# Another order for the 863 steps of a decoder kernel that interleaves four engines

## The chip, the cores and the metric

One Trainium2 chip, eight cores. Every core runs the same program on its own 4 of the 32 sequences, and the cores never talk to each other. The metric is the device time of the slowest core, in microseconds (us), and smaller is better. A core has five engines that run side by side, each through its own list of instructions in a fixed order: PE (TensorE, matrix products), DVE (VectorE), ACT (ScalarE), POOL (GpSimd) and SP (here for transfers alone). An instruction that waits for a semaphore holds back all that stand behind it on its engine.

## What is computed

Three layers, each followed by a layer norm, on x of 32 sequences x 128 tokens x 128 channels. Cut to its core:

```python
x = layernorm(x + mixer(x))                       # residual + norm
x = layernorm(x + cross_attention(x, ctx_1024))
x = layernorm(x + quantised_ffn(x))               # 128 -> 512 -> 128

# mixer: rms norm, causal conv of 4 taps, silu, three projections (dt, v, gate),
#        dt = clip(softplus(dt_raw + bias)), v rotated by rope, decayed cumulative
#        sums in chunks of 32 tokens, mix over 16 heads, times gate, projection,
#        residual inside as well
# cross attention, 16 heads of 8 channels, 128 queries x 128 keys:
scores = (q @ k.T) / sqrt(8)
top = the 32 largest scores of each query         # the rest is set to -inf
out = softmax(scores over top) @ v @ Wo + bo
```

The inputs are float32. The costly part is the choice of the 32 largest of 128 scores for each of 4 x 16 x 128 queries of a core.

## The kernel before

The attention of a core is cut into 32 **units** of two heads of one sequence (unit u is sequence u // 8). A unit passes these steps, each named `step.u`:

- `scores.u` (PE) makes 2 x 128 scores of 128 queries in ps_scores, and `scores_copy.u` (ACT, L1085) brings them to sc_sb.
- `highs.u` and `lows.u` (DVE, L899) compare the first 64 keys with the last 64 and write the larger and the smaller ones to `split`, for two units at a time (so they stand at even u, and wait for the copy of unit u + 1).
- `top.n` (DVE, L866 MAX8 and L886 MATCH_REPLACE8) is a round that finds the next 8 largest of both heads: rounds 4u to 4u + 3 belong to unit u. Rounds 0 and 1 read 64 columns, rounds 2 and 3 read 128. The fourth has no replacement, save in the last unit.
- `gaps.u` (POOL, L787) subtracts the 32nd largest, `turn_gaps.u` (PE, L1734) turns the result into ps_rank, `signs.u` (ACT, L1342 and L1344) makes two masks of it, `rank.u` (PE) counts ties in ps_rank, and `barred.u` (ACT, L1351) marks what is left out. ps_rank is one bank, so `turn_gaps.u+1` waits for `barred.u`: this is the **rank loop**.
- `falls.u` (POOL, L797) subtracts the largest, `weigh.u` and `bar_rest.u` (PE) bring it and the mark into ps_probsT, `exps.u` (ACT, L1368) takes the exponential, and `times_v.u` (PE) multiplies with the values.

`falls.u` waits for `bar_rest.u-2`, since its buffer has two places. The mixer runs in three groups (sequence 0, sequence 1, sequences 2 and 3), and the steps behind the attention in three others (sequences 0 and 1, 2, 3). Units 8 to 15 need the mixer of group 1, units 16 to 31 that of group 2: its chain ends in `x1.g`, `x1_turn.g`, `x1T_copy.g`, `project_q.g` and `q_copy.g`. Behind the attention of an output group f come `normalise` (POOL, L804), `on_turn.f` (PE, L1816), `oT_copy.f`, `attn_out.f`, a norm, then `xq_turn.f`, `xqT_copy.f`, `hidden.f`, rounding, `ffn_out.f`, `out_sum.f`, `out_rstd.f` and `out.f`. `warm.n` and `idle.n` are products into a bank that nobody reads; they keep PE running.

All engines read one list, ORDER, from top to bottom, and each takes the steps that have a part on it:

```python
            for step, n in ORDER:
                run(step, n)
```

So the list sets the order on each engine and nothing else: what waits for what stands in the steps. `top_round` waits at its first round for its unit's `highs`, and `halves` for the copied scores:

```python
                v.wait_ge(q["scores_copied"], which[-1])
```

Of the kernel before, what the change touches and what calls it, by code (L numbers as in the profile page):

```python
# [95 lines left out]
def head_masks():  # L96
# [18 lines left out]
    vin.0 squares.1 decay.0 gate_exp.0 chunk_cum.0 ctx_turn.1 decays.0 gate_cap.0 mk.0 chunk_decay.0 setup_mix.0
    warm.7 state.0 chunk_exps.0 rms.1 seed.0 mk_copy.0 carry_cum.0 xs.1 carry.0 gate_sigmoid.0 raw_start.0
    setup_wo.0 squares.2 mix.0 xs_turn.1 warm.8 gated.0 rms.2 project_out.0 first_raw.0 xn.1 k_copy_high.0
    mixer_sum.0 warm.9 clip_xn.1 conv.1 mixer_rstd.0 ctxT_copy.1 first_scores.0 mixer_offset.0 project_v.0 xs.2 x1.0
    project_kv.1 top.0 conv_exp.1 x1_turn.0 xs_turn.2 conv_cap.1 x1T_copy.0 falls.0 top.1 xn.2 project_q.0 clip_xn.2
# [5 lines left out]
    decays.1 scores.7 chunk_decay.1 highs.4 gate_exp.1 idle.1 k_copy_low.1 state.1 silu.2 turn_gaps.1 top.16
    v_attn_copy.1 scores_copy.7 falls.1 project_dt.2 top.13 chunk_exps.1 signs.1 ctx_turn.2 idle.2 seed.1 gate_cap.1
    bar_rest.0 rank.1 carry_cum.1 top.11 carry.1 exps.0 top.14 idle.3 dt_exp.2 barred.1 gaps.2 mix.1 gate_sigmoid.1
    top.15 turn_gaps.2 lows.4 weigh.1 mx_copy.1 ctxT_copy.2 highs.6 times_v.0 gated.1 signs.2 top.20 dt_cap.2
    bar_rest.1 mixer_residual.1 project_out.1 falls.2 top.17 exps.1 rank.2 idle.4 mixer_sum.1 gaps.3 top.24 barred.2
    mixer_mean.1 turn_gaps.3 top.28 weigh.2 mixer_spread.1 project_kv.2 mixer_rstd.1 top.18 softplus.2  # L130
    mixer_offset.1 bar_rest.2 idle.5 x1.1 lows.6 signs.3 top.19 x1_turn.1 rank.3 top.29 gaps.4 x1T_copy.1 exps.2
    project_q.1 top.21 falls.3 barred.3 q_copy.1 cum.2 quantise_w1.0 weigh.3 turn_gaps.4 top.22 scores.8
    scores_copy.8 top.25 signs.4 scores.9 cap_cum.2 top.23 rank.4 quantise_bias.0 top.26 scores_copy.9
    project_values.2 k_copy_low.2 bar_rest.3 scores.10 highs.8 gaps.5 times_v.1 top.30 barred.4 falls.4 times_v.2
    scores_copy.10 v_copy.2 idle.6 top.32 decay.2 turn_gaps.5 scores.11 exps.3 idle.7 signs.5 top.27 idle.8 weigh.4
    top.31 gaps.6 scores_copy.11 chunk_cum.2 rank.5 project_gate.2 falls.5 highs.10 bar_rest.4 barred.5 top.36
    exps.4 rope.2 turn_gaps.6 k_copy_high.2 weigh.5 top.40 bar_rest.5 scores.12 top.44 exps.5 signs.6 top.33 rank.6
    v_attn_copy.2 vin.2 lows.8 idle.9 gate_exp.2 idle.10 lows.10 decays.2 idle.11 gaps.7 top.34 project_vT.0
    scores_copy.12 idle.12 falls.6 barred.6 scores.13 top.35 vT_copy.0 gate_cap.2 turn_gaps.7 times_v.3 state.2
    falls.7 weigh.6 top.37 gaps.8 bar_rest.6 mixer_residual.2 signs.7 top.45 chunk_decay.2 rank.7 scores_copy.13  # L140
    falls.8 top.38 chunk_exps.2 exps.6 seed.2 barred.7 gate_sigmoid.2 carry_cum.2 turn_gaps.8 top.41 scores.14
    carry.2 weigh.7 signs.8 top.39 bar_rest.7 top.42 scores_copy.14 gaps.9 mix.2 exps.7 rank.8 times_v.4 top.46
    mx_copy.2 weigh.8 barred.8 gated.2 top.43 turn_gaps.9 bar_rest.8 scores.15 highs.12 gaps.10 signs.9 times_v.5
    top.47 project_out.2 top.48 gaps.11 exps.8 rank.9 scores_copy.15 fold.0 top.52 falls.9 barred.9 mixer_sum.2
# [1818 lines left out]
```

## Time and profile before

| | us |
|---|---|
| median of 3 runs | 134.67 (134.51 to 134.71) |
| the profiled execution | 134.88 |
| its span on the slowest core (core 5) | 133.2 |
| spans of the eight cores | 131.3 to 133.2 |
| busy PE, DVE, ACT, POOL | 116.0, 114.2, 109.9, 78.3 |

The span runs from the first to the last instruction of the program; 1.7 us of the profiled execution lie around it. TensorE's granted clock is 1.00 in all cores. Times in the rows are counted from the span's start on core 5. "[0.47 <-ACT sc_sb L1085]" behind a row means that its engine was idle for 0.47 us before it and that an ACT instruction that writes sc_sb ended the wait. A row of two instructions (x2) gives the start of the first and the time to the end of the last. On an engine the next instruction starts some 0.1 us before the former ends in the record, so sums go by the distance of starts.

### The profile page before, as it was taken

How to read it: one execution, taken by the hardware profiler on the slowest of the kernel's cores; microseconds unless marked ns; L12 is line 12 of the kernel's file. 1: busy time of each engine (PE TensorE's matmuls, PEld its weight loads, DVE VectorE, ACT ScalarE, POOL GpSimd, SP SyncE). 2: the span in 40 equal slices, each digit the busy share in tenths (PEclk: the TensorE clock that was granted, in tenths of full speed). 3: DMA queues.
4: the chain of work that ended last, by engine and by line, in shares of the span. 5: the costliest groups of instructions: out<-in, count | busy, mean ns of one | idle time of the engine just before them, and what ended most of it. 6: DMA issues, size and time to landing. Idle time of an engine off the chain costs nothing.

```text
span 133.2 us, 3317 instructions; the slowest of 8 cores (131.3 to 133.2 us)
## 1 busy us (share of the span) xinstructions
PE 116.0 (87%) x791; PEld 89.4 (67%) x791; DVE 114.2 (86%) x728; ACT 109.9 (83%) x361; POOL 78.3 (59%) x179
## 2 busy tenths in 40 slices
PE   5799998697897989698999999998899788898687
PEld 3468777364765848486786698685788665877465
DVE  5436678999999899999999999999999999983441
ACT  3266989998899989878999879799989989999552
POOL 7753464498668998776528863448474766522100
DMA  3791000000000000000000000000000000010001
GB/s 68 172 298 60 0 5 7 0 0 0 0 2 5 0 0 2 0 2 0 5 0 0 2 7 0 2 0 2 0 5 0 0 2 0 3 39 5 0 0 39
DMA packets 3068, 2.45 MB, mean 18 GB/s; under 512 B 229, under 2 KB 2794, under 8 KB 3050
## 3 DMA queue, kind: packets, MB, share of 16 engines
q1 hardware_dynamic: 2906, 2.18, 6.1%
q8 instruction: 6, 0.10, 0.3%
q14 instruction: 12, 0.10, 0.2%
q10 hardware_dynamic: 144, 0.07, 0.2%
HBM read 1.99 MB, written 0.26 MB: 17 GB/s over the span
## 4 chain that ended last, share of the span: by engine, by line
PE 50%; ACT 20%; DVE 10%; issue 9%; POOL 8%; DMA 2%; ACTq 0%; POOLq 0%
PE ps_probsT L1502 9%; PE ps_ctx L1502 9%; PE ps_scores L1502 8%; PE ps_rank L1502 7%; PE ps_rank L1734 5%; PE ps_d L1502 4%; PE ps_b L1502 3%; ACT barredT L1351 3%; PE ps_e L1502 2%; DVE split L886 2%; DVE top L866 2%; DMA x_sb<-in_x 2%; ACT signT L1342 2%; DVE split L899 2%; POOL gap L787 1%
## 5 line engine op out<-in xcount | busy, mean ns | idle before, releaser
L866 DVE MAX8 top<-split 128x8 f32<-128x64 f32 (+1 forms) x240 | 47.7, 248 | 0.0
L886 DVE MATCH_REPLACE8 split<-top,split 128x64 f32<-128x64 f32 (+1 forms) x180 | 40.3, 232 | 0.0
L787 POOL TENSOR_TENSOR gap<-sc_sb,top 128x256 f32<-128x256 f32 x31 | 20.5, 665 | 13.7 <-DVE top L866 13.3
L1502 PE MATMUL ps_scores<-kmaskT,qT 128*128 128x256 f32 x62 | 19.9, 402 | 3.0 <-ACT sc_sb L1085 2.5
L797 POOL TENSOR_TENSOR fall<-sc_sb,top 128x256 f32<-128x256 f32 x31 | 19.4, 631 | 5.0 <-PE ps_probsT L1502 3.5
L1502 PE MATMUL ps_probsT<-ident_sb,fall 128*128 128x128 f32 x124 | 20.0, 284 | 0.3
L1502 PEld LDWEIGHTS ps_probsT<-ident_sb,fall 128*128 128x128 f32 x124 | 16.5, 191 | 1.6 <-issue 1.0
L1502 PEld LDWEIGHTS ps_ctx<-vaug,prT 128*128 128x128 f32 x120 | 15.6, 192 | 0.6 <-ACT prT L1368 0.2
L1734 PE MATMUL ps_rank<-ident_sb,gap 128*128 128x128 f32 x62 | 12.6, 285 | 3.9 <-ACT barredT L1351 2.6
L1351 ACT ACTIVATE barredT<-ps_rank,cst 128x256 bf16<-128x256 f32 x31 | 14.7, 474 | 1.2 <-PE ps_rank L1502 0.7
L1502 PE MATMUL ps_ctx<-vaug,prT 128*128 128x9 f32 x120 | 15.1, 242 | 0.0
L899 DVE TENSOR_TENSOR split<-sc_sb 128x256 f32<-128x256 f32 (+1 forms) x32 | 14.1, 470 | 0.9 <-ACT sc_sb L1085 0.9
L886 DVE MATCH_VALUE_LOAD split<-top,split 128x8 f32 x180 | 14.6, 81 | 0.0
L1342 ACT ACTIVATE signT<-ps_rank 128x256 bf16<-128x256 f32 x31 | 11.9, 383 | 2.6 <-PE ps_rank L1734 2.3
L1344 ACT ACTIVATE nonzeroT<-signT 128x256 bf16<-128x256 bf16 x31 | 12.9, 417 | 1.0
L1502 PEld LDWEIGHTS ps_scores<-kmaskT,qT 128*128 128x128 f32 x62 | 9.4, 190 | 6.5 <-ACT sc_sb L1085 4.0
L1085 ACT ACTIVATE sc_sb<-ps_scores 128x256 f32<-128x256 f32 x31 | 11.7, 379 | 1.3 <-PE ps_scores L1502 0.8
L1368 ACT ACTIVATE prT<-ps_probsT 128x256 f32<-128x256 f32 x31 | 11.7, 377 | 0.9 <-PE ps_probsT L1502 0.7
L1734 PEld LDWEIGHTS ps_rank<-ident_sb,gap 128*128 128x128 f32 x62 | 7.0, 145 | 7.5 <-issue 4.0
L1502 PE MATMUL ps_rank<-nonzeroT,by_nonzero 128*128 128x256 bf16 x31 | 8.6, 277 | 1.4 <-ACT nonzeroT L1344 1.2
L1502 PE MATMUL ps_ctx<-half 128*128 128x256 bf16 x56 | 9.5, 273 | 0.0
L1502 PE MATMUL ps_d<-half 128*128 128x256 bf16 x39 | 8.4, 356 | 1.0 <-POOL half L619 1.0
(335 smaller groups left out, 250.2 us busy)
## 6 DMA issues: line engine op xcount, KB each, us to landing
w_sb<-in_w SPq DMA_DIRECT2D x2, 256.0 KB
wts<-in_weights SPq DMA_DIRECT2D x2, 192.0 KB, 5.0
win_sb<-in_in_proj_w SPq DMA_DIRECT2D x1, 256.0 KB, 5.0
cst<-in_late SPq DMA_DIRECT2D x1, 204.5 KB, 5.1
x_sb<-in_x SPq DMA_DIRECT2D x1, 192.0 KB, 6.7
ctx_sb<-in_ctx SPq DMA_DIRECT2D x1, 192.0 KB, 6.8
out<-out_sb SPq DMA_DIRECT2D x1, 128.0 KB, 1.9
out<-out_sb SPq DMA_DIRECT2D x2, 64.0 KB, 1.6
```

Of the source, the lines that this page charges most:

```text
L787: g_.tensor_tensor(gap[:, u % MARKS, :, :], sc_sb[:, s, :, :], top[:, s, :, TOPK - 1:TOPK].broadcast_to([P, HG, S]), ALU.subtract)\
L797: g_.tensor_tensor(fall[:, u % MARKS, :, :], sc_sb[:, s, :, :], top[:, s, :, 0:1].broadcast_to([P, HG, S]), ALU.subtract)\
L866: ins = v.max(top[:, s, j, 8 * r:8 * r + 8], left(j))
L886: ins = v.match_replace(after(j), top[:, s, j, 8 * r:8 * r + 8], left(j), TAKEN)
L899: v.tensor_tensor(split[:, p:p + n, :, at], sc_sb[:, s:s + n, :, 0:HALF], sc_sb[:, s:s + n, :, HALF:S], op).then_inc(q[made], 1)
L1085: return a.activation(out_, in_, ACT.Identity, bias=bias, scale=scale)
L1342: a.activation(signT[:, n, :], ps_rank[:, GAP_AT], ACT.Sign).then_inc(q["signs_made"], 1)
L1344: a.activation(nonzeroT[:, n, :], signT[:, n, :], ACT.Square).then_inc(q["nonzero_made"], 1)
L1351: a.activation(barredT[:, u % MARKS, :], ps_rank[:, RANK_AT], ACT.Relu, bias=rank_from)\
L1368: ins = a.activation(out_, in_, ACT.Exp, scale=SCALE)
L1502: return t.matmul(out_, lhsT, rhs, start=start, stop=stop)
L1734: ins = t.transpose(ps_rank[:, token(j)], gap[:, u % MARKS, j, :], ident)
```

## The change

The list ORDER is replaced by another one from a planner that reckons with longer TensorE times. It has the same steps, the same number of `idle` and `warm` products, and no step is altered. Each engine does the same up to the first scores: DVE until 26 us, ACT, PE and POOL until 18 to 19 us. Of the list:

```diff
-    q_copy.0 top.2 scores.1 conv.2 top.3 scores_copy.1 gaps.0 conv_sigmoid.1 highs.1 scores.2 lows.1 top.4
-    v_attn_copy.0 turn_gaps.0 conv_exp.2 silu.1 top.5 project_dt.1 project_values.1 scores_copy.2 top.6 dt_exp.1
...
+    q_copy.0 clip_xn.2 top.2 scores.1 conv.2 top.3 scores_copy.1 gaps.0 conv_sigmoid.1 highs.1 lows.1 scores.2 top.4
+    silu.1 conv_exp.2 falls.1 top.5 project_dt.1 project_values.1 scores_copy.2 top.6 dt_exp.1 scores.3 v_copy.1
```

**Place one: DVE before and at the comparison for units 10 and 11.** Here cdr is the chunk sum of group 2, the first L899 row ahead of it (in the new list) is the `highs` of units 8 and 9. The list before:

```order
L899 TENSOR_TENSOR split<-sc_sb 128x4x64
L866 MAX top<-split 128x8 x2
L886 MATCH_REPLACE split<-top,split 128x128 x2
L866 MAX top<-split 128x8 x2
L886 MATCH_REPLACE split<-top,split 128x64 x2
L866 MAX top<-split 128x8 x4
L968 SCALAR_TENSOR_TENSOR cdr<-keepc,cc 128x7
L899 TENSOR_TENSOR split<-sc_sb 128x4x64
```

and the new one:

```order
L899 TENSOR_TENSOR split<-sc_sb 128x4x64
L968 SCALAR_TENSOR_TENSOR cdr<-keepc,cc 128x7
L899 TENSOR_TENSOR split<-sc_sb 128x4x64
L866 MAX top<-split 128x8 x2
L886 MATCH_REPLACE split<-top,split 128x64 x2
L866 MAX top<-split 128x8 x6
L886 MATCH_REPLACE split<-top,split 128x64 x2
L899 TENSOR_TENSOR split<-sc_sb 128x4x64 x2
```

The `highs` of units 10 and 11 (the last L899 of both pieces) now has `lows` of units 8 and 9 and one more round (`top.36`) ahead of it; its own `lows` follows it at once.

**Place two: PE around the turn of sequence 2's attention output** (L1816, which waits for POOL's `normalise.2`), at units 24 to 26. Before:

```order
L1734 MATMUL ps_rank<-ident_sb,gap 128x128 x2
L1502 MATMUL ps_probsT<-ident_sb,fall 128x128 x2
L1502 MATMUL ps_probsT<-barredT,bar 128x256
L1502 MATMUL ps_b<-x1h,ident_sb 128x128
L1816 MATMUL ps_c<-ident_sb,on 128x128
L1502 MATMUL ps_rank<-signT,by_sign 128x256
L1502 MATMUL ps_rank<-nonzeroT,by_nonzero 128x256
L1502 MATMUL ps_ctx<-vaug,prT 128x9 x2
L1734 MATMUL ps_rank<-ident_sb,gap 128x128 x2
```

and now:

```order
L1734 MATMUL ps_rank<-ident_sb,gap 128x128 x2
L1502 MATMUL ps_probsT<-ident_sb,fall 128x128 x2
L1502 MATMUL ps_probsT<-barredT,bar 128x256
L1502 MATMUL ps_rank<-signT,by_sign 128x256
L1502 MATMUL ps_rank<-nonzeroT,by_nonzero 128x256
L1502 MATMUL ps_probsT<-ident_sb,fall 128x128 x2
L1734 MATMUL ps_rank<-ident_sb,gap 128x128 x2
L1816 MATMUL ps_c<-ident_sb,on 128x128
L1502 MATMUL ps_ctx<-vaug,prT 128x9 x2
```

The rank products of unit 25 and the turned gaps of unit 26 moved from behind L1816 to ahead of it. On POOL, `gaps.26` moved ahead of `normalise.2`, and `gaps.27` ahead of `falls.26` and `falls.27`, where it stood behind both.

**Place three: the end of PE's list**, from the last turn for the feed-forward part (`xq_turn.2`, L1852 into ps_d). ps_c is output group 1 here and ps_d group 2. Before:

```order
L1852 MATMUL ps_d<-ident_sb,q2 128x128
L1502 MATMUL ps_rank<-half 128x256 x3
L1502 MATMUL ps_c<-x2,ident1024 128x128
L1502 MATMUL ps_c<-biasq,ident16 128x128
L1502 MATMUL ps_scores<-pick,biasq 128x512
L1502 MATMUL ps_scores<-xqT,w1T 128x128 x4
L1502 MATMUL ps_d<-x2,ident1024 128x128
L1502 MATMUL ps_d<-biasq,ident16 128x128
L1502 MATMUL ps_c<-w2T,hq 128x128 x4
L1502 MATMUL ps_d<-w2T,hq 128x128 x4
```

and now:

```order
L1852 MATMUL ps_d<-ident_sb,q2 128x128
L1502 MATMUL ps_ctx<-half 128x256 x6
L1502 MATMUL ps_scores<-pick,biasq 128x512
L1502 MATMUL ps_scores<-xqT,w1T 128x128 x4
L1502 MATMUL ps_c<-w2T,hq 128x128 x4
L1502 MATMUL ps_d<-x2,ident1024 128x128
L1502 MATMUL ps_d<-biasq,ident16 128x128
L1502 MATMUL ps_d<-w2T,hq 128x128 x4
```

`ffn_out.1` (ps_c<-w2T,hq) moved ahead of `ffn_residual.2` (the two rows into ps_d), and `ffn_residual.1` left this place for one ahead of L1852, with six idle products in its stead.

## Rows read from the trace of the kernel before

**Rows 1.** Windows: stretch, its length, busy PE, PEld, DVE, ACT, POOL, then PEclk.
```profile
20.00:40.00 20.00, 16.46 (x100) 12.44 (x100) 19.32 (x133) 18.06 (x61) 13.59 (x31) 1.00 0.01 2
60.00:80.00 20.00, 19.01 (x138) 15.07 (x137) 20.00 (x142) 17.69 (x58) 12.41 (x22) 1.00 0.01 2
100.00:115.00 15.00, 12.58 (x103) 10.18 (x102) 15.00 (x110) 13.94 (x49) 9.42 (x18) 1.00 0.00 1
```

**Rows 2.** Waits of DVE from 18 to 120 us: total, times, longest.
```profile
DVE split L899 <- ACT sc_sb L1085: 0.9, 2, 0.5
...
DVE carr L968 <- POOL seeds L580: 0.2, 1, 0.2
```

**Rows 3.** Timeline of DVE: the comparisons for units 1, 4-5, 10-11 and 16-17.
```profile
21.90 0.58 DVE L899 TENSOR_TENSOR split<-sc_sb 128x128 f32<-128x128 f32 x2 [0.46 <-ACT sc_sb L1085]
...
29.14 0.43 DVE L899 TENSOR_TENSOR split<-sc_sb 128x256 f32<-128x256 f32 x1
...
46.56 1.04 DVE L899 TENSOR_TENSOR split<-sc_sb 128x256 f32<-128x256 f32 x1 [0.47 <-ACT sc_sb L1085]
...
71.18 0.75 DVE L899 TENSOR_TENSOR split<-sc_sb 128x256 f32<-128x256 f32 x2
```

**Rows 4.** Timeline of ACT: copies of units 1, 5 and 17, and `q_copy.2`.
```profile
21.48 0.38 ACT L1085 ACTIVATE sc_sb<-ps_scores 128x256 f32<-128x256 f32 x1
...
27.37 0.38 ACT L1085 ACTIVATE sc_sb<-ps_scores 128x256 f32<-128x256 f32 x1
...
67.55 1.92 ACT L1085 ACTIVATE qT<-ps_d,vec 32x256 f32<-32x256 f32 x4
...
70.67 0.38 ACT L1085 ACTIVATE sc_sb<-ps_scores 128x256 f32<-128x256 f32 x1
```

**Rows 5.** The page's costliest groups: count, busy us, mean ns, idle before.
```profile
L866 DVE MAX8 top<-split 128x8 f32<-128x64 f32 (+1 forms) x240 | 47.7, 248 | 0.0
...
L899 DVE TENSOR_TENSOR split<-sc_sb 128x256 f32<-128x256 f32 (+1 forms) x32 | 14.1, 470 | 0.9 <-ACT sc_sb L1085 0.9
```

**Rows 6.** Timeline of POOL: beside the comparison of 46.56, and at units 25 to 27.
```profile
46.59 0.73 POOL L530 TENSOR_TENSOR ra<-v_sb,cst 128x256 f32<-128x256 f32 x1
...
105.70 0.91 POOL L804 TENSOR_TENSOR on<-ctxo,rden 128x128 f32<-128x128 f32 x1 [0.46 <-ACT rden L1386]
...
109.02 0.61 POOL L797 TENSOR_TENSOR fall<-sc_sb,top 128x256 f32<-128x256 f32 x1 [1.27 <-PE ps_probsT L1502]
109.60 0.61 POOL L787 TENSOR_TENSOR gap<-sc_sb,top 128x256 f32<-128x256 f32 x1
```

**Rows 7.** Timeline of PE at unit 25: L1816 and the next gaps.
```profile
106.67 0.33 PE L1816 MATMUL ps_c<-ident_sb,on 128*128 128x128 f32 x1 [0.95 <-POOL on L804]
...
107.91 0.41 PE L1734 MATMUL ps_rank<-ident_sb,gap 128*128 128x128 f32 x2 [0.35 <-ACT barredT L1351]
```

**Rows 8.** Timelines of ACT and DVE behind the last round of the last unit.
```profile
119.17 0.29 DVE L886 MATCH_REPLACE8 rest<-top,rest 128x128 f32<-128x128 f32 x1
...
121.38 0.17 DVE L1039 RECIPROCAL last_rden<-sums 128x2 f32<-128x2 f32 x1 [0.75 <-ACT top_exps L1329]
```

**Rows 9.** Timelines of ACT, PE and DVE: the end of both last output groups.
```profile
126.46 0.71 ACT L1445 ACTIVATE hq<-hu,minus_magic 128x512 bf16<-128x512 f32 x1
...
127.24 0.44 PE L1502 MATMUL ps_d<-x,ident 128*128 128x128 f32 x2
...
127.77 0.40 PE L1502 MATMUL ps_c<-w2T,hq 128*128 128x128 bf16 x4
...
129.73 0.20 ACT L1118 ACTIVATE rs<-lnv 128x1 f32<-128x1 f32 x1
129.84 0.28 ACT L1116 ACTIVATE lnv<-mv,eps_sb 128x1 f32<-128x1 f32 x1
...
129.42 0.18 DVE L995 BATCH_NORM_AGGREGATE mv<-bst 128x2 f32<-128x6 f32 x1
...
130.39 0.41 DVE L1004 TENSOR_SCALAR out_sb<-ps_d,mv,rs 128x128 f32<-128x128 f32 x1 [0.78 <-ACT rs L1118]
```

More of the change, by code:

```diff
@@ L115 @@
[L115 to L119, printed above, removed]
@@ L125 @@
[L125 to L129, printed above, removed]
@@ L130 @@
[L130 to L144, printed above, removed]
@@ new lines @@
+    silu.1 conv_exp.2 falls.1 top.5 project_dt.1 project_values.1 scores_copy.2 top.6 dt_exp.1 scores.3 v_copy.1
+    dt_cap.1 project_kv.1 softplus.1 top.7 rope.1 scores_copy.3 cum.1 k_copy_low.1 scores.4 highs.2 project_gate.1
+    lows.2 turn_gaps.0 scores_copy.4 cap_cum.1 top.8 signs.0 decay.1 top.9 vin.1 gate_exp.1 decays.1 conv_cap.2
+    mixer_residual.1 top.12 k_copy_high.1 scores.5 gate_cap.1 weigh.0 top.10 gaps.1 scores_copy.5 conv_sigmoid.2
+    scores.6 chunk_cum.1 highs.4 idle.0 chunk_decay.1 idle.1 state.1 scores_copy.6 rank.0 chunk_exps.1 top.16
@@ new lines @@
+    gate_sigmoid.1 seed.1 silu.2 barred.0 lows.4 v_attn_copy.1 carry_cum.1 top.13 turn_gaps.1 carry.1 scores.7
+    signs.1 idle.2 top.14 ctx_turn.2 bar_rest.0 mix.1 scores_copy.7 rank.1 falls.2 top.11 project_dt.2 exps.0
+    barred.1 idle.3 top.15 gaps.2 weigh.1 mx_copy.1 top.20 dt_exp.2 bar_rest.1 gaps.3 turn_gaps.2 highs.6 exps.1
+    gated.1 signs.2 top.17 project_out.1 top.24 rank.2 ctxT_copy.2 times_v.0 mixer_sum.1 barred.2 top.28
+    mixer_mean.1 weigh.2 mixer_spread.1 dt_cap.2 top.18 bar_rest.2 turn_gaps.3 mixer_rstd.1 project_kv.2 signs.3
@@ new lines @@
+    mixer_offset.1 top.29 falls.3 x1.1 top.21 quantise_w1.0 exps.2 x1_turn.1 rank.3 top.19 weigh.3 x1T_copy.1
+    softplus.2 top.22 project_q.1 barred.3 times_v.1 q_copy.1 times_v.2 lows.6 gaps.4 cum.2 scores.8 falls.4
+    turn_gaps.4 top.25 scores_copy.8 residual.0 signs.4 top.23 scores.9 cap_cum.2 idle.4 top.26 bar_rest.3 decay.2
+    rank.4 scores_copy.9 project_values.2 k_copy_low.2 gaps.5 top.30 scores.10 exps.3 highs.8 barred.4
+    scores_copy.10 chunk_cum.2 turn_gaps.5 v_attn_copy.2 idle.5 chunk_decay.2 lows.8 v_copy.2 weigh.4 top.32 falls.5
@@ new lines @@
+    scores.11 signs.5 bar_rest.4 top.27 rank.5 exps.4 top.31 gaps.6 scores_copy.11 top.36 barred.5 scores.12 rope.2
+    k_copy_high.2 turn_gaps.6 highs.10 weigh.5 lows.10 bar_rest.5 scores_copy.12 top.40 project_vT.0 signs.6
+    project_gate.2 top.44 scores.13 chunk_exps.2 decays.2 rank.6 times_v.3 top.33 vin.2 scores_copy.13 times_v.4
+    barred.6 top.34 gaps.7 gate_exp.2 scores.14 exps.5 falls.6 vT_copy.0 turn_gaps.7 top.37 idle.6 gate_cap.2
+    weigh.6 top.35 state.2 bar_rest.6 gaps.8 signs.7 top.45 rank.7 seed.2 exps.6 falls.7 mixer_residual.2
@@ L188 @@
+    hidden.2 clip_hidden.2 ffn_out.1 ffn_residual.2 out_sum.1 out_mean.1 ffn_out.2 out_spread.1 warm.11 out_sum.2
+    out_rstd.1 out_rstd.2 out_offset.1 out.1 out.2 warm.12 warm.13
     """.split())]
```

100 lines of the change are left out of this document (52 added, 48 removed).

## The prediction

> **What bounds the kernel now.** I read the windows first, then the waits of DVE, then single rows where a wait ends, since a new order can only win back waits. From 60 to 80 us DVE is busy for 20.00 of 20 us, from 20 to 40 for 19.32, from 100 to 115 for 15.00 of 15 [rows 1]. ACT follows with 17.69, 18.06 and 13.94. PE shows 19.01, 16.46 and 12.58, but its share overlaps and holds idle products. TensorE's granted clock is 1.00 in all three stretches, its upper level of 2.4 GHz, so the clock is no term. Between 18 and 120 us, the first scores' own wait aside, DVE waits for two things only: twice for copied scores, 0.9 us together, and once for `seed.1`, 0.2 us [rows 2]. The former are 0.46 us at the comparison for unit 1 and 0.47 us at that for units 10 and 11 [rows 3]. Since no step changes, DVE keeps all its work: **in this long middle the order can give back at most 0.46 + 0.20 + 0.47 = 1.13 us** of waits, and can lose without such a bound. Behind the last round of unit 31, at 119.17 + 0.29 = 119.46 us [rows 8], a serial tail of some 11.3 us follows to DVE's last instruction at 130.39 + 0.41 [rows 9], where single waits count.
>
> **The DVE waits in the middle.** I follow DVE, as the full engine, and ask at each wait how much work stands ahead of it on either side now.
>
> Unit 1: the copy of unit 1 ends at 21.48 + 0.38 = 21.86 [rows 4], DVE takes it at 21.90 [rows 3]. Ahead of it ACT now also has `v_attn_copy.0`, one instruction, while PE has lost `project_kv.1` ahead of `x1_turn.0`, so that the chain x1, turn, copy, `project_q.0` starts a little sooner. The instruction fills idle time that ACT had between links of this chain. Bounds: a loss of 0.38 (a whole instruction of ACT as in [rows 4]) to a gain of 0.3; I take 0.05, since an instruction more and a product less nearly cancel.
>
> `seed.1`: POOL ran `falls.1` directly ahead of it. That step moved up by ten places on POOL, where POOL waits for ACT anyway. DVE also does `lows.4` before it comes to the scan that waits, 0.75 / 2 = 0.38 us [rows 3]. Wait gone: 0.20. If instead `cap_cum.1`, which moved behind three instructions of `rope.1`, makes the chain late, it stays: 0.
>
> Units 10 and 11 (place one of the change): DVE has more ahead: `lows.8`, 0.38 us, and the round `top.36` with two MAX8 at 47.7 / 240 = 0.20 us [rows 5] and two replacements, which I take at about as much in this narrow form: 0.8. Together 1.0 to 1.2. ACT has `v_attn_copy.2` and `exps.4` more ahead of the copy of unit 11, 2 x 0.38 at the most [rows 4], some 0.55 to 0.75. DVE arrives 0.25 sooner for the two gains above. So the wait becomes 0.47 - 1.1 + 0.65 + 0.25 = 0.27, and 0.1 with the smaller price of ACT. I take a gain of 0.25, between 0 and 0.47.
>
> **Together 0.5 us, between -0.4 and 1.13.**
>
> **The hand-over to group 2.** The comparison for units 16 and 17 starts at 71.18 [rows 3], the copy that it needs ends at 70.67 + 0.38 = 71.05 [rows 4]: only 0.13 us of slack. The new order puts `top.63` (two MAX8, 0.40 us) behind it, and DVE is 0.5 ahead from above, so DVE comes 0.9 us sooner and would wait 0.9 - 0.13 = 0.77 us if the copy stayed where it is. Against that stands that the chain to `q_copy.2` (67.55, [rows 4]) is now less held up: `chunk_decay.2` has left its place behind `gaps.8` on POOL for one ahead of `falls.5`, `mixer_mean.2` stands ahead of `gaps.11` and no longer behind two more steps, and PE does `mix.2`, `project_out.2` and `x1_turn.2` with two to four fewer steps ahead. Several POOL instructions of 0.61 us each [rows 6] leave the chain's path; two are enough. ACT has as much ahead of the copy as before, but waits inside this chain that can close. I take 0 loss here; the bound is 0.77 and becomes the first rival.
>
> Unit 5 is the other place where a copy comes later: it ended at 27.37 + 0.38 = 27.75 [rows 4], 1.39 us ahead of DVE's 29.14 [rows 3]. Ahead of it stand `k_copy_low.1`, two instructions, and `decays.1` and `gate_exp.1`, three, while `conv_sigmoid.2` left, two: a net of three, 1.1 us at 0.38 [rows 4]. So 0.25 us are left, enough. The later comparisons have DVE and ACT shifted by less than they were apart.
>
> **DVE's own time.** DVE's time is not quite fixed. The comparison at 46.56 took 1.04 us [rows 3] where its like at 29.14 took 0.43, and POOL began a two-input instruction of 0.73 us at 46.59 [rows 6]. The 32 comparisons have a mean of 470 ns [rows 5]; over 430 that makes 32 x 0.04 = 1.3 us of such stretching in all, more where one meets a long POOL instruction. The new order removes these meetings or makes others. At the same place `highs` and `lows` of units 10 and 11 now follow each other while POOL still has its three `rope.2` instructions to do, and `highs.14` and `lows.22` moved. Nothing says that there will be fewer: I take 0, with 0.6 either way.
>
> The row shows a comparison that more than doubles beside POOL. The Trainium skill, "SBUF — State Buffer", section "SBUF: two separate sides", says that a Vector instruction with two SBUF inputs and a GpSimd instruction that reads SBUF exclude each other for a whole instruction. By that rule a pair of comparisons among back-to-back POOL instructions pays twice; by the row alone it pays once.
>
> **The end of the attention.** DVE's last round ends at 119.46, yet its reciprocal starts at 121.38 after a wait of 0.75 for ACT [rows 8]: here ACT and the rank loop lag behind. Two causes lie at units 25 to 27. PE stood 0.95 us at L1816 for POOL's `normalise.2` (105.70 + 0.91), with `rank.25` behind it, and the next turned gaps then waited 0.35 for `barred.25` [rows 6, 7]. And POOL stood 1.27 us at `falls.27` with `gaps.27` behind it until 109.60 [rows 6]. The new order puts `rank.25` ahead of L1816 and `gaps.27` ahead of `falls.27` (place two), so the loop gains most of a microsecond there. What then comes last is DVE itself and the ACT work behind `exps.29`, which is the same set of steps. So the gain that arrives is between 0 and the wait of 0.75; since ACT was full and only short waits were left, I take 0.15.
>
> **The tail.** Place three: `ffn_out.1` had to wait behind `ffn_residual.2` from 127.24 to 127.77 though its input was ready at 126.46 + 0.71 = 127.17 [rows 9]. It now starts 0.53 sooner. `out_rstd.1` then ends at 129.93 - 0.53 = 129.40, and `out_rstd.2` no longer queues behind it on ACT: it started at 129.84, while its input was there at 129.42 + 0.18 = 129.60. With 0.05 to get going that is 129.65, a gain of 0.19; `out.2` and the store follow. The six idle products instead of three and `ffn_residual.1` ahead of `hidden.2` cost about the same. I take 0.2, between 0 and 0.3.
>
> **Sum.** 0.5 + 0 + 0 + 0.15 + 0.2 = 0.85 us. The profiled execution took 134.88, so 134.03; the median of the runs is 0.21 below it, so 133.8.
>
> **Rivals.** (1) *ACT takes back what DVE gains.* The copy of unit 17 ends at 71.05 as before. DVE then waits 0.77 at the comparison for units 16 and 17: 0.5 - 0.77 = -0.27 for the middle (it starts 0.1 sooner, but owes `top.63`), and with 0.35 from the end 134.67 + 0.27 - 0.35 = 134.6. For it: ACT has 17.69 of 20 us busy [rows 1] and nothing less ahead of this copy; against it, the steps that left the chain. (2) *Slower: group 2 is late.* The same place, but the chain to `q_copy.2` gets another pair of masks between its links on ACT, 2 x 0.38 us, so that the copy ends at 71.8. DVE, due at 71.18 - 0.40 = 70.8 in its old pace, starts 1.0 late, and every unit behind it shifts: 134.67 + 1.0 - 0.35 = 135.3. It decides from the point where the copy ends later than 70.8 + 0.35 = 71.1. (3) *Meetings with POOL.* At units 10 and 11 `highs` and the `lows` right behind it each meet an instruction of `rope.2` and stretch by 1.04 - 0.43 = 0.6 us [rows 3], once more than before: 133.8 + 0.6 = 134.4. For it: `rope.2` is three instructions of 0.73 us in a row [rows 6] and starts at the same time relative to DVE; against it: POOL may as well be the one that waits. The Trainium skill's "SBUF — State Buffer" (same section) would have it so. (4) *Everything closes*: 1.13 + 0.4 + 0.3 = 1.8 us, 132.9.
>
> **Numbers.** My forecast, with the spread of its terms (133.2 to 134.3): 0.62. Rival 1 0.12, rival 2 0.10, rival 3 0.08, rival 4 0.04, slower in a way that I don't see 0.04. A measurement of this kernel can tell about 0.2%, 0.27 us, from no change. Rival 1 is no change, rival 3 lies just beyond that edge: faster 0.71 (the forecast, rival 4, most of rival 3), within 0.2% 0.15, slower 0.14. The range leaves out rival 2 and most of rival 4: 133.1 to 134.7.
>
> **What would show it.** Right: no wait of DVE for copied scores over 0.3 us, the comparison for units 16 and 17 starting by 70.4 without a wait, the last round's end by 119.0, DVE's reciprocal within 1.8 us of it, no 0.95 at L1816, and `out_rstd.2` starting within 0.1 of its input. Wrong: a new DVE wait at units 4, 16 or 18, comparisons whose mean is over 0.49 us, or a gap between the last round and the reciprocal that grew.

## The result

| | before | changed | ratio, 95% interval |
|---|---|---|---|
| median in us | 134.75 | 133.89 | 0.9922 (0.9904 to 0.994) |
| the same two kernels in a second group of runs | 135.1 | 133.96 | 0.9913 (0.9889 to 0.9936) |
| the profiled execution | 134.88 | 134.30 | |
| its span on the slowest core | 133.2 (core 5) | 132.5 (core 2) | |

The changed kernel is faster by 0.78%, 1.05 us. The ratio leaves out the few executions in a slower state (one of 20 before, two of 20 changed), which the medians still hold, so the medians are only 0.86 us apart. The forecast was 133.8, a gain of 0.87 us. The size is right and two of its parts are not, as the profile shows at once.

The cores reach their first scores at different times, between 16.1 and 18.1 us in these two traces. So I cut each trace at three instants of DVE on one core: start of the first scores (L961), end of the last round, end of the last instruction.

| | first scores | last round ends | last instruction ends | between 1 and 2 | between 2 and 3 |
|---|---|---|---|---|---|
| before, core 5 | 17.70 | 119.46 | 130.80 | 101.76 | 11.34 |
| changed, core 2 | 18.06 | 119.76 | 130.18 | 101.70 | 10.42 |

Of 0.98 us, 0.06 come from the long middle and 0.92 from behind the last round. The means of all eight cores say the same: 101.63 and 101.65 us for the middle, so nothing was won there, and 11.34 and 10.44 behind it. The prediction had 0.5 and 0.35.

### The profile page after: what moved, and what is told of

It reads as the page before. It is cut to its first block, busy times and chain, and to the rows that moved or that the text cites. A ratio compares the mean times of both kernels' runs of the same rounds, so it can differ in the third digit from the quotient of the medians.

```text
span 132.5 us, 3317 instructions; the slowest of 8 cores (130.6 to 132.5 us)
## 1 busy us (share of the span) xinstructions
PE 115.6 (87%) x791; PEld 90.5 (68%) x791; DVE 114.4 (86%) x728; ACT 109.5 (83%) x361; POOL 78.8 (59%) x179
## 4 chain that ended last, share of the span: by engine, by line
DVE 44%; PE 20%; ACT 16%; issue 9%; POOL 5%; DMA 4%; SPq 1%; ACTq 0%; DVEq 0%; POOLq 0%
DVE top L866 19%; DVE split L886 17%; DVE split L899 5%; DMA wts<-in_weights 4%; PE ps_rank L1502 4%; PE ps_probsT L1502 3%; PE ps_scores L1502 2%; PE ps_b L1502 2%; PE ps_d L1502 2%; POOL gap L787 2%; ACT barredT L1351 2%; PE ps_ctx L1502 2%; PE ps_rank L1734 2%; ACT signT L1342 1%; ACT prT L1368 1%
## 5 line engine op out<-in xcount | busy, mean ns | idle before, releaser
L787 POOL TENSOR_TENSOR gap<-sc_sb,top 128x256 f32<-128x256 f32 x31 | 21.0, 680 | 13.0 <-DVE top L866 12.9
L899 DVE TENSOR_TENSOR split<-sc_sb 128x256 f32<-128x256 f32 (+1 forms) x32 | 13.8, 456 | 0.6 <-ACT sc_sb L1085 0.6
```

The source lines that it names most:

```text
L787: g_.tensor_tensor(gap[:, u % MARKS, :, :], sc_sb[:, s, :, :], top[:, s, :, TOPK - 1:TOPK].broadcast_to([P, HG, S]), ALU.subtract)\
L899: v.tensor_tensor(split[:, p:p + n, :, at], sc_sb[:, s:s + n, :, 0:HALF], sc_sb[:, s:s + n, :, HALF:S], op).then_inc(q[made], 1)
```

## The profile after

Windows of the changed kernel, the stretches of [rows 1], same columns:

```profile
20.00:40.00 20.00, 15.26 (x96) 12.24 (x96) 19.45 (x131) 17.72 (x58) 13.29 (x30) 1.00 0.01 2
60.00:80.00 20.00, 18.85 (x141) 15.54 (x142) 19.91 (x142) 17.20 (x55) 12.53 (x24) 1.00 0.01 2
100.00:115.00 15.00, 13.53 (x104) 10.63 (x103) 15.00 (x110) 14.44 (x51) 10.74 (x21) 1.00 0.00 1
```

DVE is as full as before. From 100 to 115 us PE has 13.53 busy (12.58 in [rows 1]), ACT 14.44 (13.94) and POOL 10.74 (9.42): the waits closed on the other three engines there. Waits of DVE from 18 to 120 us, beside [rows 2]:

```profile
DVE split L899 <- ACT sc_sb L1085: 0.6, 2, 0.5
```

This view leaves out waits under 0.15 us. The one for `seed.1` is now among these, and those for copied scores fell from 0.9 to 0.6. Timeline of DVE, beside [rows 3]: units 1 and 4-5, the scan `carry_cum.1`, the comparisons for units 8 to 11, the scan `carry_cum.2`, and the comparisons for units 16-17:

```profile
22.24 0.59 DVE L899 TENSOR_TENSOR split<-sc_sb 128x128 f32<-128x128 f32 x2 [0.46 <-ACT sc_sb L1085]
...
29.89 0.42 DVE L899 TENSOR_TENSOR split<-sc_sb 128x256 f32<-128x256 f32 x1
...
31.69 0.67 DVE L968 TENSOR_TENSOR_SCAN carr<-fade,seeds 128x4 f32<-128x4 f32 x1
...
45.02 0.67 DVE L899 TENSOR_TENSOR split<-sc_sb 128x256 f32<-128x256 f32 x1
...
48.36 1.33 DVE L899 TENSOR_TENSOR split<-sc_sb 128x256 f32<-128x256 f32 x2 [0.17 <-ACT sc_sb L1085]
...
54.79 0.57 DVE L968 TENSOR_TENSOR_SCAN carr<-fade,seeds 128x8 f32<-128x8 f32 x1
...
71.44 0.75 DVE L899 TENSOR_TENSOR split<-sc_sb 128x256 f32<-128x256 f32 x2
```

Some 0.4 us of waits is gone (0.46, 0.20 and 0.47 are now 0.46, 0.09 and 0.17; the 0.09 lies between the end of `lows.4` at 31.60 and the scan at 31.69), and DVE comes no sooner. The third row shows one place where it goes: the scan writes 4 columns and takes 0.67 us, where before it took 0.17. Before, timeline of DVE:

```profile
31.39 0.17 DVE L968 TENSOR_TENSOR_SCAN carr<-fade,seeds 128x4 f32<-128x4 f32 x1 [0.20 <-POOL seeds L580]
```

The changed kernel, timeline of POOL at the same place: `seed.1`, then `silu.2`:

```profile
31.39 0.27 POOL L580 TENSOR_TENSOR seeds<-fin,fade 128x3 f32<-128x3 f32 x1 [0.44 <-ACT fade L1204]
31.63 0.72 POOL L521 TENSOR_TENSOR xc<-z,zs 128x256 f32<-128x256 f32 x1
```

The scan ends at 31.69 + 0.67 = 32.36 us, within 0.01 of the end of `silu.2` (31.63 + 0.72 = 32.35). The other scan of this kind, `carry_cum.2`, also grew, from 0.17 us (at 55.40 before) to 0.57; it starts 0.07 us behind POOL's `falls.7` (54.72). I call this a meeting: a DVE instruction with two inputs beside a product of POOL. The comparisons meet as well, at 45.02 (0.67 us) and at 48.36 (two in 1.33), but before they met more at this place: besides the 1.04 us of [rows 3] stood `lows.8` and `lows.10`, timeline of DVE before:

```profile
50.12 1.29 DVE L899 TENSOR_TENSOR split<-sc_sb 128x256 f32<-128x256 f32 x2
```

That is 2.3 us for the three comparisons `highs.10`, `lows.8` and `lows.10`, and 1.7 now (0.41 for `lows.8` at 45.70, and 1.33). The sum of all comparisons on the page is hardly lower than in [rows 5]:

```profile
L899 DVE TENSOR_TENSOR split<-sc_sb 128x256 f32<-128x256 f32 (+1 forms) x32 | 13.8, 456 | 0.6 <-ACT sc_sb L1085 0.6
```

Now place two. The changed kernel, timelines of PE (beside [rows 7]) and of POOL (beside [rows 6]):

```profile
107.46 0.41 PE L1734 MATMUL ps_rank<-ident_sb,gap 128*128 128x128 f32 x2
107.71 0.27 PE L1816 MATMUL ps_c<-ident_sb,on 128*128 128x128 f32 x1
```

```profile
107.69 0.72 POOL L787 TENSOR_TENSOR gap<-sc_sb,top 128x256 f32<-128x256 f32 x1 [0.25 <-DVE top L866]
108.37 1.19 POOL L797 TENSOR_TENSOR fall<-sc_sb,top 128x256 f32<-128x256 f32 x2
```

No wait is left at L1816 (0.95 before) nor at the turned gaps of unit 26 (0.35), and POOL no longer stands 1.27 us at `falls.27` with `gaps.27` behind it. Behind the last round, timeline of DVE before (the row that [rows 8] leave out, between their two) and changed:

```profile
120.13 0.49 DVE L1036 SCALAR_TENSOR_TENSOR masked<-rest,ex 128x128 f32<-128x128 f32 x2 [0.67 <-ACT ex L1357]
```

```profile
119.67 0.48 DVE L1036 SCALAR_TENSOR_TENSOR masked<-rest,ex 128x128 f32<-128x128 f32 x2
120.77 0.17 DVE L1039 RECIPROCAL last_rden<-sums 128x2 f32<-128x2 f32 x1 [0.61 <-ACT top_exps L1329]
```

DVE waited twice there, 0.67 and 0.75 us, and now once, 0.61. The end, timelines of PE, ACT and DVE beside [rows 9]:

```profile
126.82 0.39 PE L1502 MATMUL ps_c<-w2T,hq 128*128 128x128 bf16 x4
127.04 0.44 PE L1502 MATMUL ps_d<-x,ident 128*128 128x128 f32 x2
```

```profile
129.06 0.20 ACT L1118 ACTIVATE rs<-lnv 128x1 f32<-128x1 f32 x1
129.21 0.29 ACT L1116 ACTIVATE lnv<-mv,eps_sb 128x1 f32<-128x1 f32 x1
```

```profile
128.99 0.18 DVE L995 BATCH_NORM_AGGREGATE mv<-bst 128x2 f32<-128x6 f32 x1
129.77 0.41 DVE L1004 TENSOR_SCALAR out_sb<-ps_d,mv,rs 128x128 f32<-128x128 f32 x1 [0.60 <-ACT rs L1118]
```

`out_rstd.2` starts 0.04 us after its input (0.24 before), and the last wait of DVE is 0.60 instead of 0.78.

## The experiments

The list ORDER alone differs between all kernels. Both lists have done the same 676 steps when `top.108` is next, so they can be joined there: a prefix of one list, then what is left in the order of the other.

Theory **L**, from the trace after: behind the last round the rank loop (turned gaps, signs, rank, barred) was what ended last, and place two gives nearly all. Against it stands the prediction's own sizing (middle 0.5, end 0.15, tail 0.2). Theory **M**: in the middle DVE's gain goes into meetings with POOL. Its rival is that the copies are late anyway.

The table has every kernel. The two columns in us are the stretches of the table above, on one core at full clock (in brackets); "0.987" says in how many of the executions of one core TensorE's mean granted clock was below 1. Each ratio is against the kernel before in its own group of runs. In the kernels that keep the middle of the list before, the stretch to the last round differs by up to 0.3 us between the cores of one execution (101.54 to 101.83 in e4, for one), so 101.54 for e2 is no gain; the cores of the changed kernel lie within 0.06 of each other.

| kernel | ratio (95%) | to last round | behind it | 0.987 |
|---|---|---|---|---|
| before | 1 | 101.76 (5) | 11.34 | 224 of 688 |
| tail alone (e1) | 0.9976 (0.9955 to 0.9996) | 101.78 (1) | 11.13 | 30 of 96 |
| end alone (e2) | 0.9867 (0.9838 to 0.9895) | 101.54 (6) | 10.43 | 0 of 40 |
| middle alone (e3) | 0.9982 (0.9959 to 1.0005) | 101.64 (1) | 11.38 | 0 of 96 |
| units 24 to 27 alone (e4) | 0.9904 (0.9874 to 0.9934) | 101.77 (1) | 10.57 | 0 of 56 |
| rank.25 alone (e5) | 0.9995 (0.9977 to 1.0014) | 101.78 (1) | 11.35 | 33 of 96 |
| gaps.27 alone (e6) | 0.9987 (0.997 to 1.0004) | 101.79 (1) | 11.25 | 32 of 96 |
| changed, again (e7) | 0.9913 (0.9889 to 0.9936) | 101.69 (2) | 10.46 | 0 of 48 |
| changed, silu.2 moved (e8) | 0.9897 (0.9855 to 0.9939) | 101.70 (6) | 10.44 | 0 of 48 |
| three engines (e9) | 1.0058 (1.0034 to 1.0083) | 101.59 (0) | 11.73 | 58 of 96 |
| rounds between products (e10) | 0.9959 (0.9933 to 0.9984) | 102.01 (6) | 10.46 | 0 of 96 |
| e9 and oT_copy.1 (e11) | 1.0013 (0.9999 to 1.0027) | 101.61 (0) | 11.34 | 18 of 96 |
| more rounds between (e12) | 0.9874 (0.9843 to 0.9906) | 101.20 (2) | 10.46 | 0 of 48 |

### The tail alone (e1)

```diff
-    ffn_residual.2 clip_hidden.2 ffn_out.1
+    clip_hidden.2 ffn_out.1 ffn_residual.2
```

> The order before, with one exchange: PE does ffn_out.1 ahead of ffn_residual.2. Both the prediction and the reading of the new trace give 0.19 us less than the kernel before (a ratio of about 0.9986), since ffn_out.1 no longer waits 0.53 us behind a product of the other group and out_rstd.2 no longer queues behind out_rstd.1 on ACT. The rival: ACT and DVE have another piece of the tail that is just as late, so that 0.0 arrives.

The ratio is 0.9976, and in the trace the stretch behind the last round is 11.13 to 11.17 us on the cores at full clock, 0.17 to 0.21 less. This term stands as it was worked out.

### The end, the middle, and both (e2, e3, e7)

```diff
 # e2: the list before up to times_v.21, then the new one
-    top.108 turn_gaps.24 weigh.23 top.102 scores.30
+    top.108 scores.30 turn_gaps.24 top.102 times_v.22
...
 # e3: the new list up to the same point, then the one before
```

> The order before up to its step 676 (top.108 of unit 27 is next; both orders have done the same set of steps there), then the new order. The prediction's own sizes for this part are 0.15 (end of attention) and 0.2 (tail), 0.35 us together, a ratio of 0.9974. The theory from the new trace, that the rank loop was what ended last and that nearly all of the gain arises here, says 0.9 to 1.0 us, a ratio of 0.993.

> The complement: the new order up to step 676, then the order before. The prediction's size for the middle is 0.5 us less, a ratio of 0.9963. The theory from the new trace says 0.0 (DVE's last round came only 0.06 us sooner there) give or take 0.15, and no more if the rank loop is what ends last, since it would hold the end where it was.

> The changed kernel again, on the chip of the other runs: 0.992, and no core with a granted clock of 0.987. By the sum of its parts as they were measured apart (end 0.9867, middle 0.9982) it would be 0.985; the traces say that the middle gives nothing, which makes it as fast as the end alone: both within 0.2 us of each other.

The end alone is at least as fast as the whole change (0.9867 against 0.9913, intervals that overlap; 10.43 and 10.46 us behind the last round). The middle alone is 0.9982. Its interval holds both 1 and the 0.9963 of the prediction's size, so here the trace decides: 101.64 us, where the eight cores of the kernel before lie between 101.54 and 101.78. So theory L holds: the gain is made in the last quarter. By its ratio e2 is 1.8 us faster and by its trace 0.9; the last section says how much of that the record explains.

### Sixty steps (e4)

```diff
 # as e2, but the new order for 60 steps only, then the list before
-    normalise.2 top.107 on_turn.1 rank.25 exps.24 highs.28 oT_copy.1 gaps.26 ... barred.25 ... falls.27 exps.25 ... gaps.27
+    rank.25 top.107 exps.24 inverse.2 highs.28 weigh.25 gaps.26 barred.25 ... normalise.2 turn_gaps.26 on_turn.1 ... gaps.27 ... exps.25 ... oT_copy.1 ... falls.27
```

> As the end alone, but with the new order for 60 steps only, around units 24 to 27: rank.25 and the turned gaps of unit 26 ahead of L1816, gaps.27 ahead of falls.26 and falls.27; units 28 to 31 and the tail keep the order before. If the lag of the rank loop arises at place two, most of it arrives: 0.7 to 0.8 us less, a ratio of 0.994, and the wait of 0.75 us at DVE's reciprocal goes. If it arises in units 28 to 31 (falls.30, last_exps.31, neg_max.30), no more than 0.2 arrives. The prediction's size was 0.15.

The ratio is 0.9904 and the stretch behind the last round 10.57, 0.77 us less. The lag of the loop arises within these 60 steps, which hold place two, and nearly all of it arrives (the turned gaps of unit 27 start 0.83 sooner). One part of the expectation fell: the wait at the reciprocal stayed at 0.71 us, and the other one, 0.67 us at `masked`, went in its stead.

### Which of the steps does it (e5, e6, e9, e11)

```diff
 # e5: PE alone
-    on_turn.1 rank.25
+    rank.25 on_turn.1
 # e6: POOL alone
-    falls.27 exps.25 attn_out.1 top.113 gaps.27
+    gaps.27 falls.27 exps.25 attn_out.1 top.113
 # e9: PE, ACT and POOL at units 25 and 26
-    normalise.2 top.107 on_turn.1 rank.25 exps.24 highs.28 oT_copy.1 gaps.26 times_v.24 lows.28 barred.25
+    gaps.26 normalise.2 top.107 rank.25 turn_gaps.26 on_turn.1 exps.24 highs.28 barred.25 oT_copy.1 times_v.24 lows.28
 # e11: e9, and on ACT also
-    oT_copy.1 ... signs.26 ... exps.25
+    signs.26 ... exps.25 oT_copy.1
```

> The order before with one exchange on PE: the rank products of unit 25 go ahead of the turn that waits 0.95 us for normalise.2 (L1816). Loop theory: rank.25 runs inside that wait, some 0.5 us sooner; barred.25, the turned gaps of unit 26, bar_rest.25, falls.27 and gaps.27 follow by 0.5 to 0.6, and the wait of 0.75 us at DVE's reciprocal shrinks to about 0.2. Also fewer executions of a core should show the granted clock of 0.987 (29 in 100 before), since PE is idle for less at a stretch. A ratio of 0.993 to 0.996. The prediction's own size for the whole end was 0.15, and by it half of that would arrive here: 0.9995.

> The order before with one step moved on POOL: gaps.27 goes ahead of falls.27, which waited 1.27 us there. Loop theory: the turned gaps of unit 27 wait for barred.26 (110.04) almost as long as they waited for gaps.27 (110.21), so this alone gives 0.2 us at the most, and the clock keeps its share of 0.987. A ratio of 0.9985 to 1.0. If POOL's wait was the main cause instead, the wait at the reciprocal falls by 0.5 and more.

> The order before with four steps moved, on three engines at once: gaps.26 ahead of normalise.2 (POOL), rank.25 and the turned gaps of unit 26 ahead of on_turn.1 (PE), barred.25 ahead of oT_copy.1 (ACT). PE's exchange alone gave 0.0 because barred.25 still stood behind oT_copy.1 on ACT, and that behind on_turn.1. Loop theory, mended by this: now the loop of units 25 and 26 no longer waits for normalise.2, barred.25 comes 0.9 us sooner and the turned gaps of unit 26 0.8; the wait of 0.75 us at DVE's reciprocal shrinks below 0.3, and no core shows the granted clock of 0.987. A ratio of 0.990 to 0.993. Rival: falls.27 with gaps.27 behind it is just as late as before and takes 0.5 back: 0.996.

> The kernel with four steps moved on three engines, which was slower than before by 0.6 us, with one more: oT_copy.1 goes behind exps.25 on ACT, so that signs.26 no longer stands behind a copy that waits for the later on_turn.1 (the turn of sequence 2's output). Loop theory: signs.26 then starts with the turned gaps of unit 26, 1.0 us sooner than in that kernel; the loop gains 0.4 to 0.75 us against the kernel before, the wait at DVE's reciprocal shrinks to 0.4 or less: a ratio of 0.992 to 0.997. If instead gaps.27 behind falls.27 holds the loop by itself, the ratio is 1.0. The share of core executions with a clock of 0.987 is open; it should fall if PE's wait at the turn does.

None of the four gives more than 0.1 us, and e9 loses 0.4 in the trace. The table shows starts in us before the end of the core's last round, as in "before, barred.25: 107.30 - 119.46 = -12.16", on cores at full clock.

| | rank.25 | barred.25 | turned gaps 26 | signs.26 | barred.26 | gaps.27 | turned gaps 27 | reciprocal |
|---|---|---|---|---|---|---|---|---|
| before | -12.63 | -12.16 | -11.55 | -11.11 | -9.90 | -9.87 | -9.20 | 1.92 |
| e5 | -13.50 | -12.16 | -11.55 | -11.11 | -9.90 | -9.87 | -9.20 | 1.93 |
| e6 | -12.64 | -12.17 | -11.55 | -11.11 | -9.90 | -11.74 | -9.28 | 1.83 |
| e9 | -13.50 | -12.74 | -12.12 | -10.61 | -9.40 | -9.88 | -8.78 | 2.32 |
| e11 | -13.50 | -12.73 | -12.11 | -11.66 | -10.02 | -9.87 | -9.20 | 1.93 |
| e4 | -13.89 | -12.95 | -12.35 | -11.90 | -10.65 | -12.07 | -10.03 | 1.11 |
| changed | -13.83 | -12.89 | -12.29 | -11.84 | -10.59 | -12.07 | -9.97 | 1.01 |

Two chains meet at the turned gaps of unit 27: `barred.26` and `gaps.27`, which start only 0.03 us apart before. In e5 rank.25 comes 0.87 sooner and `barred.25` not at all. Timeline of ACT in e5:

```profile
107.18 0.37 ACT L1085 ACTIVATE oT<-ps_c,vec 128x128 f32<-128x128 f32 x1 [0.41 <-PE ps_c L1816]
107.45 0.47 ACT L1351 ACTIVATE barredT<-ps_rank,cst 128x256 bf16<-128x256 f32 x1
```

`barred.25` stands behind `oT_copy.1`, which waits for `on_turn.1`. In e6 `gaps.27` is 1.87 sooner and the loop only 0.08, since `barred.26` is still where it was. In e9 the same copy holds `signs.26`, now behind an `on_turn.1` that comes later. Timeline of ACT in e9 (barred.25, oT_copy.1, signs.26):

```profile
106.52 0.47 ACT L1351 ACTIVATE barredT<-ps_rank,cst 128x256 bf16<-128x256 f32 x1
107.70 0.37 ACT L1085 ACTIVATE oT<-ps_c,vec 128x128 f32<-128x128 f32 x1 [0.70 <-PE ps_c L1816]
...
108.65 0.39 ACT L1342 ACTIVATE signT<-ps_rank 128x256 bf16<-128x256 f32 x1
```

e11 frees `signs.26` and `barred.26` comes 0.12 sooner, but now POOL holds the other chain. Timeline of POOL in e11, core 1 (falls.27, gaps.27):

```profile
107.70 0.61 POOL L797 TENSOR_TENSOR fall<-sc_sb,top 128x256 f32<-128x256 f32 x1 [1.25 <-PE ps_probsT L1502]
108.27 0.61 POOL L787 TENSOR_TENSOR gap<-sc_sb,top 128x256 f32<-128x256 f32 x1
```

So e11's turned gaps of unit 27 start at -9.20, as before, and the last case of its expectation holds. But `barred.26` would have let them come only 0.12 sooner: on ACT it stands behind `exps.25`, which waits 0.28 us for ps_probsT in e11 and not in e4. Only in e4, with both chains moved (`barred.26` by 0.75 and `gaps.27` by 2.2), do they come at -10.03, and the reciprocal follows by 0.81. Which of e4's other moves takes `barred.26` from -10.02 to -10.65 was not run apart. So the idea behind e5 and e9, that the loop of units 25 and 26 was the one late thing, has fallen: there were two, side by side.

### Meetings in the middle (e8, e10, e12)

```diff
 # e8: the changed kernel, POOL
-    seed.1 silu.2
+    silu.2 seed.1
 # e10: e8, and DVE
-    top.16 lows.4 carry_cum.1 top.13 top.14 ... highs.6 top.17 top.24 top.28 top.18
+    top.16 top.13 carry_cum.1 top.14 lows.4 ... top.17 top.18 highs.6 top.24 top.28
```

> The changed kernel with one step moved on POOL: silu.2 (0.72 us) goes ahead of seed.1, into a wait of 0.44 us for ACT, so that it no longer runs beside DVE's scan carry_cum.1. Theory that DVE instructions beside POOL work pay for it: the scan of four columns takes 0.17 us instead of 0.67, it starts 0.2 later, and everything on DVE up to highs.6 comes 0.3 us sooner; of it 0.3 minus what later waits and meetings take back arrives at the end, a ratio to the kernel before of 0.990. Rival: the 0.67 us are the scan's own (its operands come from the step before), it stays at 0.67, and the later start costs 0.2 us.

> The changed kernel with silu.2 ahead of seed.1 on POOL, and on DVE top.13 ahead of the scan carry_cum.1, lows.4 behind top.14, top.18 behind top.17 and highs.6 behind both, so that rounds (one input each) run beside POOL's products, and comparisons and the scan run where POOL stands still. Expected on DVE: scan 0.17 (0.67 in the changed kernel), lows.4 0.42 and highs.6 0.42 (0.62), so highs.8 comes 0.6 to 0.7 us sooner relative to the first scores. Theory A: DVE is the full engine, so the gain arrives at the last round, less the wait that grows at highs.10 (0.17 now): 0.4 us sooner at the end, a ratio to the kernel before of 0.989. Theory B: the chain of scores, copies and the mixer is as late as DVE, so the gain closes at the next waits for copied scores, up to 0.7 us there, and the last round ends where it did: 0.9915.

Timeline of DVE in e8 (lows.4, carry_cum.1, highs.6), then of POOL (silu.2):

```profile
31.05 0.73 DVE L899 TENSOR_TENSOR split<-sc_sb 128x256 f32<-128x256 f32 x1
31.87 0.17 DVE L968 TENSOR_TENSOR_SCAN carr<-fade,seeds 128x4 f32<-128x4 f32 x1
...
34.93 0.81 DVE L899 TENSOR_TENSOR split<-sc_sb 128x256 f32<-128x256 f32 x1
```

```profile
30.78 0.72 POOL L521 TENSOR_TENSOR xc<-z,zs 128x256 f32<-128x256 f32 x1
```

The scan is back at 0.17 us, so its 0.67 was not its own. But `lows.4` now meets `silu.2` (0.73 instead of 0.41) and `highs.6` grew from 0.62 to 0.81: the last round ends at 101.70, as in the changed kernel. The expected gain of 0.3 was paid elsewhere; the meeting moved. The ratio of 0.9897 looks like the 0.990 that was expected, but that is luck: it lies within the noise of the changed kernel's 0.9913.

e10 sets rounds beside POOL's products. Relative to the first scores `highs.8` starts at 44.19 - 17.99 = 26.20 against 45.02 - 18.06 = 26.96 in the changed kernel: 0.76 us won. Then, timelines of DVE (chunk_cum.2, lows.8, highs.10 and lows.10) and POOL:

```profile
44.78 0.58 DVE L968 TENSOR_TENSOR_SCAN cdr<-keepc,cc 128x7 f32<-128x7 f32 x1
45.28 0.41 DVE L899 TENSOR_TENSOR split<-sc_sb 128x256 f32<-128x256 f32 x1
48.10 1.85 DVE L899 TENSOR_TENSOR split<-sc_sb 128x256 f32<-128x256 f32 x2 [0.33 <-ACT sc_sb L1085]
```

```profile
44.54 0.80 POOL L787 TENSOR_TENSOR gap<-sc_sb,top 128x256 f32<-128x256 f32 x1
...
48.08 0.72 POOL L532 TENSOR_TENSOR rb<-vw_sb,cst 128x256 f32<-128x256 f32 x1
48.88 0.79 POOL L535 TENSOR_TENSOR vrot<-ra,rb 128x256 f32<-128x256 f32 x1
```

The scan meets `gaps.5` (0.58, it was 0.16), the wait grows from 0.17 to 0.33, and the two comparisons beside `rope.2` take 1.85 instead of 1.33. That is 1.10 us, more than was won, and the last round ends 0.32 later than in the changed kernel (102.01). Both theories missed: A in sign, and B named a wait of up to 0.7 that came to 0.33.

e12 draws the consequence at that place:

```diff
 # e12: e10, and DVE
-    top.36 highs.10 lows.10 top.40 top.44 top.33 top.34 top.37 top.35 state.2 top.45 carry_cum.2 top.38
+    top.36 top.33 top.37 top.34 top.38 state.2 highs.10 lows.10 top.35 top.39 top.40 carry_cum.2 top.44
```

> The kernel with rounds between POOL's products (0.9959, where 0.78 us were won up to highs.8 and 1.1 us lost at units 10 and 11 beside rope.2), with more of the same kind on DVE: the rounds top.33, top.37, top.34 and top.38 and the scan state.2 go ahead of highs.10 and lows.10, so that the comparisons run behind rope.2 and the copies of units 10 and 11 are long there. Theory that DVE is the full engine and meetings with POOL are what it loses: chunk_cum.2 and highs.10 lose no time, no wait for copied scores at highs.10, DVE is 0.8 to 1.3 us ahead of the changed kernel at carry_cum.2 and 0.5 to 1.0 at the last round if the chain of group 2's mixer comes sooner too: a ratio to the kernel before of 0.983 to 0.988. Rival: it closes at units 16 and 17, where the copy ends only when q_copy.2 allows it, and the last round comes no sooner than in the changed kernel: 0.991. Slower than that if units 10 and 11, which come later now, hold the rank loop.

```profile
50.75 0.70 DVE L968 TENSOR_TENSOR_SCAN fin<-shrink,vin 128x256 f32<-128x256 f32 x1
51.38 1.30 DVE L899 TENSOR_TENSOR split<-sc_sb 128x256 f32<-128x256 f32 x2
```

That is the timeline of DVE (state.2, then the two comparisons, with no wait ahead of them). The middle is 101.20, 0.5 us shorter than in the changed kernel, and the end is untouched, so all of it arrives: 0.9874, against 0.9913 for the changed kernel in another group of runs. Some meeting is still in the 1.30, since two free comparisons take 0.75 [rows 3]. The last round moved by the lower end of what was expected. e12 and e2 are the fastest kernels here, and their intervals overlap; by the means of the eight cores' traces e12 is 0.45 us ahead (101.21 + 10.45 against 101.68 + 10.43).

## Why the prediction came out right in size, and where its steps missed

- **What bounds the kernel: DVE in the middle, a serial tail behind it.** Right, and e12 shows it: 0.5 us that DVE wins by unit 12 arrive in full at the end.
- **The waits in the middle.** The waits went about as said (unit 1 stayed at 0.46 where 0.41 was expected, `seed.1` at 0.09 where 0 was, units 10 and 11 at 0.17 where 0.22 was). The sign "no wait over 0.3" was a slip, since the text itself left 0.41 at unit 1. But "together 0.5 us" failed: 0.06 arrived. The step that failed is the one behind it, DVE's own time.
- **Meetings with POOL.** "I take 0, with 0.6 either way" was mis-sized at one end. By the distance of starts the comparisons and scans between the first scores and the last round take 15.25 us instead of 15.05, so 0.20 of the 0.4 won from waits went there; on core 0 of both traces it is 15.24 instead of 14.83, the whole 0.4. Of the rest on core 5, 0.09 is a new short wait among the rounds (before 75.47) and 0.08 lies in the rounds themselves. The sign that I had set, a mean of the comparisons over 0.49 us, was the wrong one to watch. The mean fell to 0.456, while the scans `carry_cum.1` and `carry_cum.2`, which it leaves out, grew by 0.50 and 0.40. Rival 3's mechanism acted, but not at its place: at units 10 and 11 the comparisons take 0.6 us less than before and not 0.6 more. The new meetings are those of the two scans and of comparisons elsewhere (`highs.8` at 45.02 takes 0.67 us, and 0.46 before).
- **The hand-over to group 2.** No wait came, as taken, but not for the reason given. The comparison for units 16 and 17 starts at 71.44 - 0.36 = 71.08 counted as before (the first scores are 0.36 later in this trace), and not by 70.4, since DVE was not ahead. The copy came only 0.15 us sooner (70.88 - 0.36 against 70.67). Had DVE been 0.9 ahead, it would have waited some 0.6 us here, and rival 1 would have been nearly true. In e12, where DVE gains 0.5, the chain to the copy gains 0.5 too; `state.2`, which stands in it, is 2.6 us sooner there, and that this is why was not tested.
- **The end of the attention.** "The gain that arrives is between 0 and the wait of 0.75; I take 0.15" failed. The loop gained 0.77 us at the turned gaps of unit 27, as the text says ("most of a microsecond"), and `exps.30`, which leads on to the last group, starts 0.77 sooner; the reciprocal even 0.91. The cap was drawn from one wait, where DVE had two behind the last round, 0.67 and 0.75. And "ACT was full" was read from busy shares, where ACT was itself waiting inside this loop: it has 0.5 us more busy time in the same 15 us now.
- **The tail.** 0.2 taken; 0.19 by e1, 0.14 in the changed kernel, where 0.05 went at `hidden.2`. Right.
- **The clock "is no term".** Right for the profiled execution and wrong for the runs, where it is worth an estimated 0.2 us (last section) that the forecast did not have.
- **The sum.** 0.06 + 0.77 + 0.14 = 0.97 us by the trace, against 0.85: 0.4 too much in the middle and 0.6 too little at the end nearly cancelled. That is luck: the number was right, the split was not.

## What to carry to other kernels

Where two chains meet at one instruction, ask for each what it would be without the other; moving the steps of one alone gave 0 to 0.1 us here or even lost 0.4, and 60 steps that moved both gave 0.8. A full engine's busy time is no constant: count all its two-input instructions, scans too, against the products that the other engine runs at that time, and let work of one input run beside them (in e12 the rounds beside `rope.2` keep their 0.34 us for two MAX8 of 64 columns). And before capping a gain at a wait, sum every wait between the last full stretch and the end.
